# Expert weights stored by column, their low parts made during the first two batches, and the last batch's chain spread over the expert slots

**Trace summary.** How to read it: one execution, slowest core, us unless ns; L and a number is a source line. 1 busy time by engine, 2 the same in 40 slices (tenths; PEclk the granted TensorE clock), 3 DMA queues, 4 the chain that set the end, 5 groups by cost and what they waited for, 6 DMA issues and landing times.

```text
span 955.3 us, 15463 instructions
## 1 busy us (share of the span) xinstructions
PE 780.6 (82%) x4343; PEld 607.9 (64%) x4343; DVE 820.1 (86%) x1352; ACT 519.2 (54%) x1142; POOL 682.9 (71%) x597
## 2 busy tenths in 40 slices
PE   5587888879869779879875895699999999999950
PEld 2244556546447455455553574599999999998950
DVE  1499999999999999898999986777777777889887
ACT  2655475674494583674662534355555555554745
POOL 3067666565988898788785887578888887898630
PEclk9687895996986977968955758799999999999985
DMA  1396455345456464554552422264222233443345
GB/s 35 124 279 213 145 168 161 133 157 154 152 167 195 147 185 165 164 179 147 161 159 97 173 105 68 67 199 133 77 79 77 77 82 111 127 132 103 82 148 165
DMA packets 97190, 131.20 MB, mean 137 GB/s; under 512 B 11444, under 2 KB 72596, under 8 KB 97108
## 3 DMA queue, kind: packets, MB, share of 16 engines
q1 hardware_dynamic: 84868, 106.88, 36.8%
q0 software_dynamic: 9216, 19.04, 6.1%
q10 hardware_dynamic: 3024, 4.29, 1.6%
HBM read 102.17 MB, written 28.00 MB: 136 GB/s over the span
## 4 chain that ended last, share of the span: by engine, by line
PE 46%; DVE 18%; ACT 14%; issue 13%; POOL 7%; DMA 1%; DVEq 0%; POOLq 0%; ACTq 0%; SPq 0%
PE ps_y L685 7%; DVE state L1236 5%; PE ps_b L706 4%; DVE ps_b L1227 4%; PE ps_b L847 4%; PE ps_s L637 4%; PE ps_s L880 4%; PE ps_b L872 3%; PE ps_b L849 3%; PE ps_b L848 3%; PE ps_s L650 3%; PE ps_s L882 3%; ACT x_row L1008 3%; ACT decay L968 3%; PE ps_s L718 3%
## 5 line engine op out<-in xcount | busy, mean ns | idle before, releaser
L544 POOL TENSOR_TENSOR prod<-state,c_all 128x1024 f32<-128x1024 f32 x128 | 315.4, 2464 | 148.8 <-DVE state L1236 138.4
L1236 DVE TENSOR_TENSOR_SCAN state<-decay,ps_b 128x1024 f32<-128x1024 f32 x128 | 292.2, 2283 | 3.1
L581 POOL DMA_INDIRECT y_rows<-y_slot,y_row x144 | 149.9, 1041 | 49.5 <-DVE y_slot L1487 31.3
L685 PE MATMUL ps_y<-ident,prod 128*128 128x128 f32 x1024 | 172.0, 322 | 11.0 <-ACT yz L1034 11.0
L685 PEld LDWEIGHTS ps_y<-ident,prod 128*128 128x128 f32 x1024 | 136.1, 164 | 67.5 <-issue 58.6
L1227 DVE TENSOR_TENSOR ps_b<-dtx,ps_b 128x1024 f32<-128x1024 f32 x128 | 156.0, 1219 | 19.0 <-PE ps_b L706 18.2
L968 ACT ACTIVATE decay<-dt,a_dn 128x1024 f32<-128x1024 f32 x128 | 141.6, 1140 | 36.5 <-DVE state L1236 35.2
L517 POOL DMA_INDIRECT x_sorted<-x_row,place x128 | 130.3, 1018 | 28.8 <-issue 27.6
L706 PE MATMUL ps_b<-bc_split,pick 64*128 64x512 f32 x256 | 113.4, 529 | 45.8 <-DVE state L1236 41.7
L1147 ACT ACTIVATE act<-ps_b 128x341 f32<-128x341 f32 x144 | 65.7, 456 | 147.0 <-PE ps_b L849 146.0
L847 PE MATMUL ps_b<-w_hi,x_hi 128*128 x288 | 112.0, 389 | 5.4 <-DVE x_lo L1471 3.7
(11 more groups left out here) (182 smaller groups left out, 1315.5 us busy)
## 6 DMA issues: line engine op xcount, KB each, us to landing
c_all<-c_rows SPq DMA_DIRECT2D x128, 512.0 KB, 3.8
x_slot<-x_sorted SPq DMA_DIRECT2D x144, 65.0 KB, 1.9
u_in<-in_L_attn_u_dram SPq DMA_DIRECT2D x8, 512.0 KB, 7.4
u_res<-in_L_attn_u_dram SPq DMA_DIRECT2D x8, 512.0 KB, 6.1
x_rows<-x_row SPq DMA_DIRECT2D x8, 512.0 KB, 3.7
y_two<-y_rows SPq DMA_DIRECT2D x4, 1024.0 KB, 5.7
raw<-y_rows SPq DMA_DIRECT2D x4, 1024.0 KB, 7.8
out_dram<-x SPq DMA_DIRECT2D x8, 512.0 KB
```

Of the source, the lines that this page charges most:

```text
L544: nc.gpsimd.tensor_tensor(prod[:, n % RING, :], state[:, n % RING, :], c_all[:, n % C_RING, :], ALU.mult).then_inc(prod_ready, 1)
L581: nc.gpsimd.indirect_dma_start(y_rows[:, :], bass.IndirectOffsetOnAxis(y_row[:, s % ROW_RING:s % ROW_RING + 1], 0), y_slot[:, i, :], None) ...
L685: ins = nc.tensor.matmul(ps_y[:, j * P:(j + 1) * P], prod[:, n % RING, j * P:(j + 1) * P], ident[:], is_transpose=True, start=n == 0 and j ...
L1236: nc.vector.tensor_tensor_scan(state[:, n % RING, :], decay[:, n % RING, :], ps_b[n % 2][:], 0.0, ALU.mult, ALU.add).then_inc(state_ready, 1)
```

**Starting point.**

| | before |
|---|---|
| median of three runs | 962.68 us |
| time of the profiled execution | 957.03 us |
| its span | 955.3 us |
| TensorE matmul busy | 780.6 us (82%) |
| VectorE busy | 820.1 us (86%) |
| ScalarE busy | 519.2 us (54%) |
| GpSimd busy | 682.9 us (71%) |
| mean granted TensorE clock | 0.842 |

**Task.**

```python
# u: (8, 1024, 128) f32; D = 128, N = 16 states, E = 8 experts, hidden H = 341, top 2
x = u @ Win + b_in;  x = silu(depthwise_conv3(x) + convb)
dt = softplus(x @ Wdt + bdt);  Bm = x @ Wb + bb;  Cm = x @ Wc + bc
h[t] = exp(dt[t] * A) * h[t-1] + dt[t] * Bm[t] * x[t]       # scan over 1024 steps
y[t] = sum_n h[t, :, n] * Cm[t, n];  z = silu(u @ Wg + bg)
x1 = layernorm(u + (y * z) @ Wout + bout)
logits = x1 @ Wgate.T;  gating = softmax over the top 2 of 8
expert e: (silu(x1 @ W1[e].T) * (x1 @ W2[e].T)) @ W3[e].T
out = layernorm(x1 + sum over the two chosen experts of gate * expert)
```

**Change tried.** The host hands the kernel W1 and W2 with the input dimension on the partitions and all experts' columns in a row, and W3 by hidden chunks, padded. The plain weights are loaded early in batch 0. In 17 pieces during batches 0 and 1, ScalarE rounds a piece into a free staging tile and GpSimd subtracts it from the plain weight, which leaves the low part. In the last batch the weights are loaded again to where the high parts live, and ScalarE rounds them in place in 12 pieces. No transpose and no VectorE work on weights is left at the boundary. The tail of the last batch and the routing of the last two batches go in pieces between slots 0 and 53, the tables of the second group of slots to slots 54 to 58, the remaining scatters to slots 10 to 76. The last batch's reciprocal root is made on VectorE and the gates by Tanh. Padding rows are written by plain transfers of SyncE rather than by indirect ones of GpSimd. Buffers are laid out anew (`Room`), so that the new tiles lie only over those that are free by then. Below is the core of the diff.

```diff
@@ -325,25 +352,47 @@
         EARLY = len(NORMAL_AT)
 
 
-        preps = ([(1, c, min(HALF, E * H - c), w1) for c in range(0, E * H, HALF)]
-                 + [(2, c, min(HALF, E * H - c), w2) for c in range(0, E * H, HALF)]
-                 + [(3, c, HALF, None) for c in range(0, E * HP, HALF)])
-
-        def prep_part(i, part):
-
-            kind, cols, width, dst = preps[i]
-            if kind == 3:
-                return w3[:, cols // P:(cols + width) // P, part, :]
-            return dst[part][:, cols:cols + width]
-
-        def prep_shape(i, t):
-            return t.rearrange("p (k m) -> p k m", m=P) if preps[i][0] == 3 else t
-
-        def prep_bank(i):
-            return ps_b[i % 4 // 2][:, HALVES[i % 2]]
-
-
-        stages = [range(0, 6), range(6, 8), range(8, 10), range(10, 14), range(14, len(preps))]
+        LOWS = [(k, c, w) for k, w in ((0, EH // 5), (1, EH // 5), (2, HALF)) for c in range(0, (EH, EH, E * HP)[k], w)]
+        LOW_AT = [(0, n) for n in range(5, 11)] + [(1, n) for n in range(11)]
+        assert len(LOWS) <= len(LOW_AT) and EH % 5 == 0
+        low_part = lambda i: (raw1[:], raw2[:], raw3[:].rearrange("p k d -> p (k d)"))[LOWS[i][0]][:, LOWS[i][1]:LOWS[i][1] + LOWS[i][2]]
+        low_stage = lambda i: x1_row[1 + i % 2][:].rearrange("p n d -> p (n d)")[:, 0:LOWS[i][2]].bitcast(F32R)
+
+        SPLIT_AT = {9: (0, 1), 10: (2, 3), 11: (4, 5), 12: (6, 7), 13: (8,), 14: (9, 10), 15: (11,)}
+        KEY = 8
+
+        def split_piece(i):
+
+            k, c = i // 3, i % 3 * KEY
+            if k < 2:
+                t = (w1, w2)[k][0][:, EH // 3 * (i % 3):EH // 3 * (i % 3 + 1)]
+                return t, t.bitcast(F32)
+            t = w3[:, c:c + KEY, 0, :]
+            return (w3[:, c:c + KEY, 1, :], raw3[:, c:c + KEY, :].bitcast(F32)) if k == 2 else (t, t.bitcast(F32))
+
+        LAST = B - 1
+
+        def bank(b):
+
+            return ps_y if b == LAST else ps_s
...
+
+
+        YSUM_AT, YCOPY_AT, YTURN_AT, GATE_AT, OUT_AT, RES_AT = 0, 1, 2, 3, 4, 5
+        ROUTE6_AT, RANK6_AT = 7, 14
+        STATS7_AT, AGGR7_AT, ROOT7_AT, ROW7_AT = 19, 23, 25, 31
+        TURN7_AT, X1T7_AT, LOGIT7_AT, ROUTE7_AT, RANK7_AT = 36, 38, 39, 40, 49
+        TABLES_AT = 54
+        LATER = ([(10 + 5 * i // 3, B - 3, NT + i) for i in range(NT)]
+                 + [(23 + 5 * i // 3, B - 2, i) for i in range(NT)]
+                 + [(36 + 5 * i // 3, B - 2, NT + i) for i in range(NT)]
+                 + [(56 + 4 * i // 3, B - 1, i) for i in range(NT)]
+                 + [(67 + 4 * i // 3, B - 1, NT + i) for i in range(NT)])
+        BUMPS = [(8, B - 3, 0), (9, B - 3, 1), (32, B - 2, 0), (38, B - 2, 1), (63, B - 1, 0), (68, B - 1, 1)]
+
 
         HE = H + H % 2
@@ -397,10 +446,16 @@
                     if first and n == 3:
                         sp.wait_ge(const_ready, CONSTANTS)
                         sp.dma_start(x_sorted[PAD_TILE * P:], zeros[:]).then_inc(pad_tile_saved, 16)
-                    if first and n in (4, 6):
-                        load_w12(*((raw1, W1), (raw2, W2))[n // 6])
-                    if first and n == 8:
-                        sp.dma_start(raw3[:, :, 0:H], W3.rearrange("e d h -> d e h")).then_inc(raw_loaded, 16)
+                    if first and n in (1, 2, 3):
+                        sp.dma_start((raw1[:], raw2[:], raw3[:])[n - 1].bitcast(F32), (W1, W2, W3)[n - 1]).then_inc(raw_loaded, 16)
+                    if last and n in (2, 3, 7):
+                        k = (2, 3, 7).index(n)
+                        sp.wait_ge(dtx_ready, B)
+                        sp.wait_ge(drive_ready, (B - 1) * N)
+                        sp.wait_ge(yz_ready, B - 2 if k < 2 else B - 1)
+                        sp.dma_start((w1[0][:], w2[0][:], w3[:, :, 0, :])[k].bitcast(F32), (W1, W2, W3)[k]).then_inc(loaded_again[k], 16)
+                    if last and n >= 4 and n - 4 < E:
+                        pad(0, n - 4)
                     if n == 11:
 
                         wait(sp, res_ready, b)
@@ -448,7 +502,13 @@
                 if s in first_slot:
                     group_sorted(first_slot.index(s))
                 if s == 0:
-                    sp.wait_ge(prep_lo, len(preps))
+                    sp.wait_ge(bB_ready, B * N)
+                    sp.wait_ge(decay_ready, B * N)
+                if 0 <= s - TABLES_AT - 16 < E:
+                    pad(G - 1, s - TABLES_AT - 16)
@@ -546,6 +600,11 @@
                     if b >= LATE:
                         for k in SCATTERS_AT[n]:
                             scatter(b - LATE, k)
+                    if (b, n) in low_at:
+                        i = low_at[b, n]
+                        pool.wait_ge(low_staged, i + 1)
+                        nc.gpsimd.tensor_tensor(low_part(i), low_part(i).bitcast(F32), low_stage(i).bitcast(F32),
+                                                ALU.subtract).then_inc(low_ready, 1)
 
@@ -614,7 +650,9 @@
                     row_of(s + 3)
                 if s >= 2:
                     scatter_y(s - 2)
-                later_step(s)
+                for at, b, i in LATER:
+                    if at == s:
+                        scatter_from(b, i)
                 for b in range(MIXED):
@@ -790,45 +828,15 @@
             rows(body)
 
 
-            def turn_weights(pieces):
-                for i in pieces:
-                    if i >= 4:
-                        pe.wait_ge(prep_lo, i - 3)
-                    kind, cols, width, _ = preps[i]
-                    for c in range(0, width, P):
-                        if kind == 3:
-                            src, n = raw3.rearrange("d e h -> d (e h)")[:, cols + c:cols + c + P], P
-                        else:
-                            n = min(P, width - c)
-                            src = (raw1, raw2)[kind - 1][0:n, (cols + c) // P, :]
-                        ins = nc.tensor.transpose(prep_bank(i)[:, c:c + n], src, ident[0:src.shape[0], 0:src.shape[0]])
-                    ins.then_inc(prep_in, 1)
-
-
-            pe.wait_ge(state_ready, B * N - 1)
-            pe.wait_ge(raw_loaded, 16 * 5)
-            add_state(B - 1, N - 4)
-            turn_weights(range(0, 2))
-            add_state(B - 1, N - 3)
-            pe.wait_ge(state_ready, B * N)
-            turn_weights(range(2, 4))
-            add_state(B - 1, N - 2)
-            turn_weights(range(4, 6))
-            add_state(B - 1, N - 1)
...
             pe.wait_ge(logit_ready, B - 1)
-            turn_y(B - 1)
-            turn_weights(stages[2])
-            project_out(B - 1)
-            turn_weights(stages[3])
-            pe.wait_ge(res_ready, B)
-            rank_tokens(B - 2)
-            pe.wait_ge(rank_drained, B - 1)
-            transpose_x1(B - 1)
-            turn_weights(stages[4])
-            route_logits(B - 1)
-            pe.wait_ge(logit_ready, B)
-            rank_tokens(B - 1)
+            for n in range(N - LAG, N - 1):
+                add_state(B - 1, n)
+            turn_x(0)
...
             def hidden_one(s, p, e):
                 wait(pe, xlo_ready, s + 1)
                 wait(pe, silu_ready, s)
+                if s == 0:
+                    pe.wait_ge(state_ready, B * N - 1)
+                    pe.wait_ge(low_ready, len(LOWS))
+                    pe.wait_ge(split_ready, 3)
                 cut = bass.ds(e * H, H + H % 2)
                 three(ps_h1, x_hi[:, p, :], x_lo[:, p, :], w1[0][:, cut], w1[1][:, cut]).then_inc(h1_in, 1)
 
             def hidden_two(s, p, e):
 
+                if s == 0:
+                    pe.wait_ge(split_ready, 6)
                 cut = bass.ds(e * H, H + H % 2)
                 three(ps_h2, x_hi[:, p, :], x_lo[:, p, :], w2[0][:, cut], w2[1][:, cut]).then_inc(h2_in, 1)
 
             def turn_hidden(s, p):
@@ -900,6 +909,23 @@
                 hidden_two(s, r % 2, expert[s])
                 if s >= 2:
                     out_rows(s - 2, r % 2, expert[s - 2])
+                if s == YSUM_AT:
+                    add_state(B - 1, N - 1)
+                if s == YTURN_AT:
+                    turn_y(B - 1)
+                if s == OUT_AT:
+                    project_out(B - 1)
+                if s == RANK6_AT:
+                    pe.wait_ge(res_ready, B)
+                    rank_tokens(B - 2)
+                if s == TURN7_AT:
+                    pe.wait_ge(rank_drained, B - 1)
+                    transpose_x1(B - 1)
+                if s == LOGIT7_AT:
+                    route_logits(B - 1)
+                if s == RANK7_AT:
+                    pe.wait_ge(logit_ready, B)
+                    rank_tokens(B - 1)
...
+            def stage_low(i):
+
+                if i == 0:
+                    act.wait_ge(raw_loaded, 16 * 3)
+                wait(act, low_ready, i - 1)
+                nc.scalar.copy(low_stage(i), low_part(i).bitcast(F32)).then_inc(low_staged, 1)
+
+            def split_weight(i):
+                if i in (0, 3, 9):
+                    act.wait_ge(loaded_again[i // 3 - (i == 9)], 16)
```

(185 more changed lines are left out.)

167 lines of the change are left out of this document (71 added, 96 removed).

**Predicted.** The prediction took the slots as bound by TensorE (busy 99.97 of 100 us), with 35.7 us between last scan and first slot matmul. Its sum was 962.7 - 34 + 11 + 4 + 3, about 946 us, between 935 and 957.

**After the run.** Run time went down by 1.6%.

The changed kernel takes 948.4 us (median of four runs, 947.98 to 948.94) against 962.75 us before. The ratio is 0.9839, 95% interval 0.9817 to 0.9861. The profiled execution took 947.98 us, with a span of 946.1 us.

A forecast was written before the change was run, and what follows sets the result against it.

The forecast's parts named there:

- the serial chain left the boundary: Between last scan and first slot's matmul: nearly all of 35.7 us should go, about -34 us.
- TensorE's moved work: In the slots: five passes of eight TensorE operations at up to 1.94 us each, with ranks and bias, some 11 us.
- VectorE's moved work: In the slots: some 19 us, including 48 routing steps of 0.24 us, mostly fits VectorE's idle time; 4 us charged.
- The first stage: Staging in batches 0 and 1, ScalarE's 12 last-batch pieces and slots starting below full clock: 3 us more, an estimate.

**Why the prediction was right in its total and off in its terms.**

It said 946 us, between 935 and 957 (its own sum comes to 946.7). The time was 948.4 us. Four terms made it up.

**The main cause: the serial chain left the boundary.** The prediction counted 35.7 us between the last scan and the first slot's matmul and expected about 34 to go. On these terms it was right: from the last scan to the first slot's matmul it took 37.4 us before and 3.4 after, 34.1 less. From the last scan to the first finished slot it took 48.0 us before and 9.95 after, 38.1 less. The other 4.0 us are not the chain's: the kernel before had the tables of the second group in slots 0 to 2, so that 10.6 us passed from its first slot matmul to its first finished slot, against 6.6 now. They were only moved, and the prediction had a term for them neither here nor where they now stand (below). The prediction did not say which half of the change earns this. With the weights as in the changed kernel but the chain and the routing run in one go before slot 0, the kernel took 977.97 us, against 963.82 for the kernel before on that chip and 948.4 for the changed one: some 29.6 us of the time hang on the pieces between the slots (the two were timed on different chips, where the kernel before differed by 1 us), and the weights' new path without them is a loss of 14.2 us. The boundary of that kernel was still 42.4 us, against 48.0 before: preparing weights had run for the most part beside a chain that nearly filled the boundary by itself. No run kept the old path of the weights with the chain in pieces, so whether the pieces alone would have done as much is not shown.

**TensorE's moved work: right in kind, a little too dear.** The prediction charged 11 us for five passes of eight operations at up to 1.94 us each. TensorE's busy time over the first 64 slots rose by 9.05 us. It had miscounted: the projection and the logits are 16 operations each, so there are 56 and not 40, besides bias and ranks. But each was cheaper. A pass of eight transposes cost 1.1 us there (276 ns apiece, one overlapping the next) at a granted clock of 1.00; the 1.94 us was the price of one at the old boundary, where the granted clock was 0.50 (kernel before, columns as for the slots):

```profile
594.58:596.52 1.94, 1.94 (x9) 1.94 (x10) 0.00 (x0) 0.00 (x0) 1.33 (x3) 0.50 0.57 185
```

**VectorE's moved work: the amount was near, the mechanism wrong.** The prediction charged 4 us because VectorE would fill up with routing steps of 0.24 us. Those steps cost nothing that can be seen: over slots 8 to 28 VectorE rose to 38.9 us in 42.3 and TensorE was busy for all 42.26; these 20 slots had taken 42.1 before. TensorE's idle time rose by 5.3 us all the same, in a few slots. It idled for 2.8 us over slots 52 to 60, where one part of the tables holds VectorE for 2.5 us at a stretch; these slots took 3.4 us longer, which is most of the 4.0 us that the tables had cost ahead of the first finished slot. It idled for 1.7 us over slots 60 to 64, where ScalarE stands until a scatter has landed (2.9 us in one wait), and for 1.3 us over slots 28 to 36, with ScalarE's normalisation and another such wait. That 4 us were charged and 5.3 found is luck, since none of it is what the charge was for.

**The first stage: the term that was mis-sized.** The prediction put the making of the weights' low parts in batches 0 and 1 (the staging), ScalarE's 12 pieces in the last batch and a cold start of the slots at 3 us together. Timed side by side, the changed kernel took 949.09 us (946.81 to 950.43) and the same kernel without the staging 940.11 us (937.08 to 942.21): 9.0 us for the staging alone. The last batch, where ScalarE's 12 pieces stand, took 1.7 to 2.1 us longer in three profiles (72.5 to 72.8 us from first to last scan, against 70.7): ScalarE does two pieces (1.69 us in the chain) ahead of a decay or a normalisation, and TensorE starts the transposes of x1 1.9 us late, with the next broadcast of B behind them. That the pieces cause it is read from the chain; no run leaves them out. The term was too small because it counted the busy time of engines with room, not the waits. ScalarE's copy waits for a subtraction of GpSimd two pieces back, so ScalarE loses its lead; at step 4 of batch 1 that wait was 1.9 us, and TensorE then waited 4.44 us for ScalarE's copy of y, where in the kernel before and without the staging it waited 1.84 us. After these 4.4 us without work the two passes that followed took 5.56 us, against 2.95 in the kernel before, at a granted clock of 0.51 over 7 us against 1.00. So the stall of 5.25 us that followed is half wait and half clock. With ScalarE's copies kept and GpSimd's subtractions left out the wait was 1.84 us again and no stall followed. In time, the copies alone gave 943.73 us and the subtractions alone 941.70, against 963.82 for the kernel before on that chip. By the medians neither half alone costs what the two cost together, but the intervals (0.9758 to 0.9857 and 0.9735 to 0.9831 of the kernel before) overlap that of the changed kernel (0.9817 to 0.9861), so by time alone this is not shown.

The Trainium skill, "TensorE: Matmul & The Clock Gate", section "What's actually happening", says that the throttled clock is the default and that activity releases it. This trace agrees at both ends: the granted clock was 0.51 over the 7 us after the idle stretch, and 1.00 through the slots, where TensorE was busy for 306.43 of 316.95 us. In between, busy time alone did not tell the clock: in the kernel before TensorE was busy for all of the 5 us from 156 to 161 us, at a granted clock of 0.50:

```profile
156.00:161.00 5.00, 5.00 (x22) 4.33 (x21) 3.61 (x3) 1.40 (x2) 3.57 (x2) 0.50 0.99 324
```

The Trainium skill, "TensorE: Matmul & The Clock Gate", section "Architectural detail: the array is 16× 32×32, not 1× 128×128", says that ScalarE's and VectorE's queues are strictly first in, first out. The stalls in the slots agree: ScalarE's instruction that waited 2.9 us for a scatter held the rounding of x behind it, and with it VectorE's low part, for which TensorE waited 1.7 us.

**How the terms add up.** By the profiles the first stage lost 14.35 us. The medians differ by the same number, a coincidence: with -38.1, +14.3 and +0.25 for the other stages, they leave 9.2 us for the first, if the other stages at the median are as profiled. The 5 us between are then the quick profile of the kernel before. The parts named above, 9.0 us for the staging and 1.7 to 2.1 for the last batch, come to some 11, so this split is good to about 2 us. So the boundary brought 4 us more than the 34 forecast, the slots took 14.3 where 15 were forecast, and the first stage took 9 to 11 where 3 were forecast. The errors of 4 and of 6 us or more are of opposite sign. That the total came within 2.4 us is their cancelling, and so luck.

What stays open: how much of the staging's 9.0 us as a whole is its wait and how much the clock, beyond the one stall that is split above. One profile shows 2.8 us of direct stalls more than without staging (1.8 at step 5 and 1.0 at step 9 of batch 1). Most of the rest shows up in batch 2, where no staging runs, as 3.4 us in one profile of the changed kernel and 7.0 in another, and in batch 0 (0.5 and 2.5 us). A kernel with the copies alone lost 7 us in batch 2, at a granted clock of 0.76 against 0.83. With the subtractions alone or with no staging batch 2 kept its 66.3 us. So in all four profiles of kernels with ScalarE's copies at the start of batch 1, batch 2 took 69.7 to 73.2 us, and in all four of kernels without them 66.2 to 67.0; what carries the loss over is not shown. Moving the staging off the first steps of batch 1 gave 943.12 us, within a spread (938.31 to 948.33) that decides nothing.

**What to carry to other kernels.**

Where a boundary between two stages is full of work on three engines, look for the serial chain in it before taking away the bulk: taking away the bulk and leaving the chain shortened the boundary by only 5.6 us, less than the bulk's new path cost elsewhere, and was slower here than doing nothing (978 against 964 us), while cutting the chain into pieces between steady steps was then worth 29.6 us. Small steps on an engine with idle time are nearly free between such steps; what is paid for is work of the engine that is full, any single long piece (the 2.5 us part of the tables), and any instruction that waits for a transfer ahead of work that others wait for. A helper that makes one engine wait for another takes away that engine's lead over the next, so its price is not its busy time.

**What the runs showed of the hardware that was not expected.**

- Identical work in batch 2 took 66.2, 66.3, 69.7 and 73.2 us in different kernels, with a granted TensorE clock of 0.83, 0.83, 0.79 and 0.76. A change in the batches before it went with other low phases there, and with them several microseconds. One profile is then not enough to price a part of the first stage; batches 4 to 6 took 197 us in sum in every kernel of the table.
- The slots of these kernels did not share in this: from first to last y tile the changed kernel took 316.95 and 317.2 us in its two profiles and 317.4 us without staging, at a granted clock of 1.00. But with the chain in one go ahead of the slots, the clock was 0.86 over slots 36 to 40 and 0.87 over slots 52 to 56, with 1.75 and 2.2 us of idle TensorE in them; the changed kernel idled for 2.25 us over slots 52 to 56 and kept 1.00.
- GpSimd, with up to 0.75 scatters a slot on top of its fixed work, kept up: the 24 slots from 64 to 88, where the last of these stand, took 50.1 us against 50.0 before.
